# Two waits of the transformer tower's TensorE on all four masked score blocks instead of some

## The chip, the cores and the metric

One core of a Trainium2 chip runs the whole program in one launch. The metric is the device time in microseconds, the median of the runs shown. The engines are TensorE (PE, with its weight loads as PEld), VectorE (DVE), ScalarE (ACT), GpSimd (POOL) and SyncE (SP, which issues DMAs). Each works through its own queue in order, and they meet at semaphores only.

## What is computed

2048 tokens (16 tiles of 128) pass through a two-layer tower of width 256: an embedding lookup, a linear attention that is evaluated per tile, a quantised linear layer, a second attention with random features, a feed-forward, and a mixture of eight experts beside a shared one.

```python
h = _L0_tok_ref(x, L0_tok_weight)
h = h + _L0_attn_ref(_layernorm(h, axis=-1), ...)
h = h + _L0_ffn_ref(_layernorm(h, axis=-1), ...)
h = h + _L1_attn_ref(_layernorm(h, axis=-1), ...)
h = h + _L1_ffn_ref(_layernorm(h, axis=-1), ...)
```

Two places matter here. In the first attention each tile's scores are multiplied by a causal mask, so that the running sums over a tile's earlier tokens become plain matmuls (the key and query features are elu(x) + 1, and there is no softmax):

```python
kv_cumsum = jnp.cumsum(kv, axis=1)
num = jnp.einsum('blhe,blhef->blhf', q, kv_cumsum)
```

In the second attention the query features qp are exponentials of projected queries, and meet a per-head context:

```python
out = jnp.einsum('bhnm,bhmd->bhnd', qp, ctx) / denom[..., None]
```

## The kernel before, in words

Each tile of 128 tokens goes through three groups of stages: a_ (first attention and quantised layer), b_ (second attention) and c_ (feed-forward, router, shared expert, and the scatter of the tile's rows by expert). Every engine has its own list of pairs (lag, stage), written out by hand, and `run_steps` walks it: in step u a stage with lag n works on tile u - n. So one step of about 33 us holds stages of up to seven tiles, and with T = 16 tiles there are 22 steps. Behind them comes a second phase: the rows sorted by expert are loaded back, and 23 tiles go through their experts' weights in twelve rounds.

PSUM has eight banks, `ps[:, 0]` to `ps[:, 7]`, and each is used by several stages in turn. A stage that writes a bank waits until the bank's last reader is through. These waits are written by `after(engine, semaphore, count)` (lines 239 to 242).

Around the change:

- `a_s` (lag 1, line 1069) writes the scores of tile u - 1 into the four banks 2, 4, 3 and 5, which are `sc[0]` to `sc[3]` (line 164).
- On VectorE `a_m3`, `a_m1`, `a_m2` and `a_m0` (lines 727 to 742) multiply one bank each by the causal mask into `S_sb` and raise `scores_masked` by one. They stand in this order, with `b_cx` (a copy of the second attention's context out of PSUM, line 846) between the second and the third. The semaphore counts four for each tile, so tile t's banks are free of their reader in the order 5, 4, 3, 2.
- On TensorE `b_k` (lag 3, line 1178) writes the key features `xk` into banks 3 and 4; it is queued behind `a_s` of the same step. `b_qT` (lag 4, line 1191) transposes the query features `qf` into `qT`, banks 5 and 6, by eight 128x128 transposes. ScalarE's `b_rqT` (line 558) copies them to `qfT`, which `b_h` (line 1222) reads.
- In a step of TensorE's queue stand, from `a_s` on: a_s, a_T0, b_qk, b_qT, a_qk, c_up, b_h, b_k, b_denT, c_cn, a_num, b_dg, b_rdenT, a_den, c_dn and on to a_denT (lines 1311 to 1317).
- In a step of VectorE's queue stand around the masks: b_qs, c_o, a_vz, a_norm, a_o, a_m3, a_m1, b_cx, a_m2, a_m0, a_res, a_x, c_hid, c_res (lines 947 to 953). `c_o` waits for TensorE's second feed-forward layer, `a_x` for `a_qk`.

A helper records most matmuls, so that they share line 1031, and pairs of transposes share line 1036; the tile names tell them apart.

Of the kernel before, what the change touches and what calls it, by code (L numbers as in the profile page):

```python
# [30 lines left out]
def bass_lm_tower(nc, idx, table, w_qk0, w_v0, w_out0, cb, w_qk1, w_v1, w_out1, proj, w_ff1, w_ff2,  # L31
# [3 lines left out]
    T = idx.shape[1]  # L35
# [19 lines left out]
    with ExitStack() as ctx:  # L55
# [171 lines left out]
        def flat(v):  # L227
            return v.rearrange("p a n -> p (a n)")
# [10 lines left out]
        def after(engine, name, count):  # L239

            if count > 0:
                engine.wait_ge(S[name], count)
# [786 lines left out]
        def _(pe):  # L1029
# [112 lines left out]
            def features(banks, first_chunk):  # L1142

                for c in range(KD):
                    for g in range(2):
                        rows_of = slice(64 * g, 64 * g + 64)
                        ins = matmul(banks[:, g, c * 4 * M:(c + 1) * 4 * M],
                                     qkB[rows_of, first_chunk + c, :], proj_sb[rows_of, :], True, True)
                return ins
# [28 lines left out]
            def b_k(t):  # L1178

                if t == 0:  # L1180
                    pe.wait_ge(S["weights_scaled"], 3)
                pe.wait_ge(S["qk1_ready"], t * 4 + 4)
                after(pe, "scores_masked", (min(t + 2, T - 1)) * 4 + 3)
                features(xk, KD).then_inc(S["xk_psum"], 1)

            def b_q(t):
# [3 lines left out]

            def b_qT(t):
                pe.wait_ge(S["qfeat_ready"], t + 1)
                after(pe, "scores_masked", (min(t + 3, T - 1)) * 4 + 1)
                after(pe, "src0T_ready", min(t + 4, T - 1) + 1)
                for pair in range(PAIRS):
                    ins = pe.transpose(flat(qT)[:, pair * P:pair * P + P], flat(qf[:])[:, pair * P:(pair + 1) * P], id_sb[:])  # L1196
                ins.then_inc(S["qT_psum"], 1)
# [108 lines left out]
            def c_dn(t):  # L1306
# [5 lines left out]
                (4, b_kmB), (3, a_ffn), (1, a_v), (5, c_T5), (4, b_q), (5, c_fa), (2, a_rdenT), (5, c_fb),  # L1312
                (4, b_ctx0), (5, c_f1), (4, b_ctx1), (5, c_f2), (2, a_out), (4, b_ctx2), (3, b_T3), (4, b_ctx3),
                (1, a_s), (0, a_T0), (3, b_qk), (4, b_qT), (0, a_qk), (6, c_up), (4, b_h), (3, b_k), (4, b_denT),
                (6, c_cn), (1, a_num), (3, b_dg), (4, b_rdenT), (1, a_den), (6, c_dn), (2, a_T2), (3, b_kmT),
                (4, b_out), (3, b_dgT), (5, c_T6), (3, b_v), (5, c_lo), (5, c_ga), (1, a_denT),
# [105 lines left out]
```

## Time and profile before

| what | value |
| --- | --- |
| median of 3 runs | 761.06 us (759.9 to 762.45) |
| the profiled execution's own time | 762.45 us |
| its span | 760.6 us |
| TensorE busy / weight loads busy | 687.8 us (90%) / 562.5 us (74%) |
| VectorE busy | 478.2 us (63%) |
| ScalarE, GpSimd busy | 273.7 us (36%), 224.6 us (30%) |
| mean granted TensorE clock | 0.964 of full speed |

The profiled execution was 1.85 us longer than its span, and 1.4 us above the median. The stages of the 22 steps take about the first 580 us of the span, and the expert phase the last 160 us; between them TensorE stands still while the last expert weights arrive. In the rows, a line of the timeline merges neighbouring instructions of one form: `x8` after the tiles is how many.

### The profile page before, as it was taken

The numbers are of one execution on the slowest core, as the hardware profiler recorded it, in microseconds if no ns is written. First come the engines' busy times: TensorE is split into PE (matmuls) and PEld (weight loads), VectorE is DVE, ScalarE is ACT, GpSimd is POOL, SyncE is SP. The second block draws the span as 40 slices with busy tenths as digits, with TensorE's granted clock in tenths as the row PEclk, the third lists the DMA queues.
The fourth block names the chain that finished last, engine by engine and source line by source line (L and its number), as shares of the span: only waits on it lengthen the run. The fifth ranks groups of instructions, "written<-read, shape, count | busy, mean of one in ns | idle before, by whom it ended". The sixth has DMA issues, their size and how long they took to land.

```text
span 760.6 us, 15276 instructions
## 1 busy us (share of the span) xinstructions
PE 687.8 (90%) x5738; PEld 562.5 (74%) x5739; DVE 478.2 (63%) x1186; ACT 273.7 (36%) x664; POOL 224.6 (30%) x387
## 2 busy tenths in 40 slices
PE   4749999999999999999999999999983199999995
PEld 3527888898988889898888988888873056565653
DVE  2549887877787787778878778776656022223231
ACT  1114454353544435354443535345420012222220
POOL 4443423334232433423243332342224111211111
PEclk9959999999999999999999999999998589999999
DMA  8950000000000000000000000000047502112110
GB/s 267 383 230 1 2 2 1 16 1 16 1 16 1 16 15 2 15 2 15 2 15 16 1 16 2 15 15 1 16 155 263 104 25 62 60 47 63 62 55 18
DMA packets 14911, 38.29 MB, mean 50 GB/s; under 512 B 3195, under 2 KB 9472, under 8 KB 13440
## 3 DMA queue, kind: packets, MB, share of 16 engines
q1 hardware_dynamic: 11056, 26.91, 10.3%
q0 software_dynamic: 3792, 10.51, 4.5%
q8 instruction: 43, 0.70, 0.4%
q14 instruction: 20, 0.16, 0.1%
HBM read 28.74 MB, written 9.58 MB: 50 GB/s over the span
## 4 chain that ended last, share of the span: by engine, by line
PE 86%; POOL 4%; ACT 3%; issue 2%; DVE 2%; DMA 2%; POOLq 0%; SPq 0%; DVEq 0%; ACTq 0%
PE ps L1031 78%; PE ps L1036 5%; POOL H L364 2%; PE ps L1196 2%; DMA sorted_rows<-pads,pad_slots 1%; POOL sorted_rows L461 1%; ACT qkA L634 1%; ACT yTB L624 1%; PE ps L1325 0%; DMA yB<-sorted_rows 0%; POOL rstd L384 0%; ACT kf L548 0%; DVE xA L699 0%; PE ps L1169 0%; PE ps L1163 0%
## 5 line engine op out<-in xcount | busy, mean ns | idle before, releaser
L383 POOL TENSOR_TENSOR var_eps<-mv,ln_eps 128x1 f32<-128x1 f32 x112 | 24.1, 215 | 361.6 <-DVE mv L659 361.6
L1031 PE MATMUL ps<-yTC,we 128*128 128x128 f32 x1024 | 127.1, 278 | 0.5 <-ACT yTC L577 0.5
L1031 PEld LDWEIGHTS ps<-yTC,we 128*128 128x128 f32 x1024 | 119.1, 192 | 5.7 <-issue 5.0
L1031 PE MATMUL ps<-we,yTA 128*128 128x256 f32 (+1 forms) x288 | 98.8, 483 | 3.6 <-DVE yTA L754 1.9
L1031 PEld LDWEIGHTS ps<-we,yTA 128*128 128x128 f32 x288 | 56.2, 202 | 29.3 <-issue 21.3
L1031 PE MATMUL ps<-we,yTB 128*128 128x256 f32 (+1 forms) x216 | 72.4, 466 | 0.0
L384 POOL TENSOR_TENSOR rstd<-var_eps,pow_half 128x1 f32<-128x1 f32 x112 | 69.4, 620 | 8.8
L1031 PE MATMUL ps<-we,ffT 128*128 128x256 f32 x256 | 62.0, 386 | 0.0
L1031 PEld LDWEIGHTS ps<-we,yTB 128*128 128x128 f32 x216 | 38.7, 190 | 23.5 <-issue 21.3
L470 POOL DMA_INDIRECT out<-tmpA,home x12 | 11.8, 985 | 133.7 <-DVE tmpA L1020 133.7
L1031 PEld LDWEIGHTS ps<-we,ffT 128*128 128x128 f32 x256 | 46.3, 190 | 5.0
L724 DVE TENSOR_TENSOR S_sb<-ps,causal_sb 128x512 f32<-128x512 f32 x64 | 40.5, 674 | 0.7 <-PE ps L1031 0.7
L1011 DVE SCALAR_TENSOR_TENSOR kf<-kf,ps 128x512 f32<-128x512 f32 x12 | 8.3, 688 | 46.6 <-ACT kf L629 46.6
L1031 PEld LDWEIGHTS ps<-voB,kf 128*128 128x128 f32 x256 | 35.8, 191 | 2.1 <-DVE kf L844 0.5
L1031 PE MATMUL ps<-voB,kf 128*128 128x64 f32 x256 | 36.2, 265 | 0.2 <-DVE kf L844 0.2
L1031 PE MATMUL ps<-proj_sb,qkB 64*128 64x256 f32 x256 | 36.3, 402 | 0.0
L1031 PE MATMUL ps<-yTA,we 128*128 128x128 f32 x256 | 34.7, 294 | 1.6 <-ACT yTA L488 1.6
L1031 PEld LDWEIGHTS ps<-yTA,we 128*128 128x128 f32 x256 | 32.9, 208 | 2.4 <-ACT yTA L488 1.4
L658 DVE BATCH_NORM_STATS2 stats<-H 128x6 f32<-128x256 f32 x64 | 27.1, 424 | 10.9 <-DMA H<-table,idx_sb 9.2
L1036 PE MATMUL ps<-id_sb,yA 128*128 128x128 f32 x64 | 13.8, 299 | 21.7 <-DVE yA L663 21.7
L1031 PE MATMUL ps<-we,hT 128*128 128x256 f32 x128 | 31.6, 390 | 1.6 <-DVE hT L938 1.6
L577 ACT ACTIVATE yTC<-ps 128x256 f32<-128x256 f32 x16 | 6.1, 384 | 73.7 <-PE ps L1036 73.7
(199 smaller groups left out, 1366.8 us busy)
## 6 DMA issues: line engine op xcount, KB each, us to landing
we<-w_experts SPq DMA_DIRECT2D x8, 1536.0 KB, 13.4
home<-sorted_rows SPq DMA_DIRECT2D x23, 128.5 KB, 2.1
we<-w_ff SPq DMA_DIRECT2D x2, 1024.0 KB, 7.8
rows_sb<-rows SPq DMA_DIRECT2D x1, 1664.0 KB, 7.6
yA<-sorted_rows SPq DMA_DIRECT2D x12, 128.0 KB, 2.1
yB<-sorted_rows SPq DMA_DIRECT2D x11, 128.0 KB, 2.1
we<-w_qk SPq DMA_DIRECT2D x2, 512.0 KB, 4.3
we<-w_v SPq DMA_DIRECT2D x2, 256.0 KB, 4.3
```

Of the source, the lines that this page charges most:

```text
L364: pool.indirect_dma_start(out=H[:, t, :], out_offset=None, in_=table, in_offset=bass.IndirectOffsetOnAxis(ap=idx_sb[:, t:t + 1], axis=0)). ...
L383: link(pool.tensor_tensor(var_eps[:, k:k + 1], mv[:, k, 1:2], ln_eps[:], ALU.add))
L384: pool.tensor_tensor(rstd[:, k:k + 1], var_eps[:, k:k + 1], pow_half[:], ALU.pow).then_inc(S[f"rstd{k}_ready"], 1)
L461: pool.indirect_dma_start(out=sorted_dram, in_=pads[:], in_offset=None, out_offset=bass.IndirectOffsetOnAxis(ap=pad_slots[:, e:e + 1], axis=0)
L470: pool.indirect_dma_start(out=tokens_out, in_=ey[s], in_offset=None, out_offset=bass.IndirectOffsetOnAxis(ap=home[s][:, D:D + 1].bitcast(U ...
L624: act.activation(flat(xT[s]), banks_of[s][0][:, 0:D], ACT.Copy).then_inc(S["xT_ready"], 1)
L658: link(dve.bn_stats(stats[:, k], src))
L724: dve.tensor_tensor(S_sb[:, b], by4(sc[b]), causal_sb[:].unsqueeze(1).broadcast_to([P, 4, P]), ALU.mult).then_inc(S["scores_masked"], 1)
L1011: dve.scalar_tensor_tensor(out=eg2[s], in0=eg1[s], scalar=1.0, in1=banks_of[s][1], op0=ALU.add, op1=ALU.mult).then_inc(S["eg_ready"], 1)
L1031: return pe.matmul(o, a, b, start=start, stop=stop)
L1036: ins = pe.transpose(dst[:, c * P:(c + 1) * P], src[:, c * P:(c + 1) * P], id_sb[:])
L1196: ins = pe.transpose(flat(qT)[:, pair * P:pair * P + P], flat(qf[:])[:, pair * P:(pair + 1) * P], id_sb[:])
```

## The change

Two counts in TensorE's queue are raised. `b_k` waited for three of the four masks of tile t + 2, and now waits for all four. `b_qT` waited for the first of the four masks of tile t + 3, and now waits for all four. For the last tiles `min(..., T - 1)` names tile 15. No instruction is added, removed or moved, on any engine.

```diff
@@ b_k
                 if t == 0:
                     pe.wait_ge(S["weights_scaled"], 3)
                 pe.wait_ge(S["qk1_ready"], t * 4 + 4)
-                after(pe, "scores_masked", (min(t + 2, T - 1)) * 4 + 3)
+                after(pe, "scores_masked", (min(t + 2, T - 1)) * 4 + 4)
                 features(xk, KD).then_inc(S["xk_psum"], 1)
@@ b_qT
                 pe.wait_ge(S["qfeat_ready"], t + 1)
-                after(pe, "scores_masked", (min(t + 3, T - 1)) * 4 + 1)
+                after(pe, "scores_masked", (min(t + 3, T - 1)) * 4 + 4)
                 after(pe, "src0T_ready", min(t + 4, T - 1) + 1)
```

## Rows read from the trace of the kernel before

**Rows 1.** Page, the chain that ended last, by engine.
```profile
PE 86%; POOL 4%; ACT 3%; issue 2%; DVE 2%; DMA 2%; POOLq 0%; SPq 0%; DVEq 0%; ACTq 0%
```

**Rows 2.** Windows: stretch, length, then busy us of PE, PEld, DVE, ACT, POOL; clock.
```profile
75.00:470.00 395.00, 395.00 (x3934) 349.61 (x3930) 318.45 (x800) 178.06 (x448) 132.37 (x239) 1.00 0.02 8
```

**Rows 3.** Waits of the weight loads, 75 to 470 us: total, times, longest.
```profile
PEld ps L1031 <- issue: 15.1, 73, 0.3
PEld ps L1036 <- issue: 8.4, 26, 0.3
PEld ps L1036 <- ACT rdenTB L568: 2.4, 12, 0.2
```

**Rows 4.** Timeline around b_qT of one step (start, us, engine, line, tiles).
```profile
295.72 0.42 DVE L882 TENSOR_TENSOR tmpC<-ps,preC 128x256 f32<-128x256 f32 x1 [1.84 <-PE ps L1031]
...
299.04 0.38 ACT L488 ACTIVATE yTA<-ps 128x256 f32<-128x256 f32 x1
...
299.48 1.27 DVE L724 TENSOR_TENSOR S_sb<-ps,causal_sb 128x512 f32<-128x512 f32 x2
...
300.52 0.91 PEld L1196 LDWEIGHTS ps<-id_sb,qf 128*128 128x128 f32 x8
300.63 1.04 PE L1196 MATMUL ps<-id_sb,qf 128*128 128x128 f32 x8
300.68 0.40 DVE L849 COPY ctxbd<-ps 64x256 f32<-64x256 f32 x1
...
301.01 1.27 DVE L724 TENSOR_TENSOR S_sb<-ps,causal_sb 128x512 f32<-128x512 f32 x2
```

**Rows 5.** Timeline: the same place in tile 0's step and tile 12's.
```profile
77.71 0.91 PEld L1196 LDWEIGHTS ps<-id_sb,qf 128*128 128x128 f32 x8
...
78.19 1.27 DVE L724 TENSOR_TENSOR S_sb<-ps,causal_sb 128x512 f32<-128x512 f32 x2
...
466.41 0.91 PEld L1196 LDWEIGHTS ps<-id_sb,qf 128*128 128x128 f32 x8
...
466.75 1.27 DVE L724 TENSOR_TENSOR S_sb<-ps,causal_sb 128x512 f32<-128x512 f32 x2
```

**Rows 6.** Timeline: where TensorE did wait for VectorE, in two other places.
```profile
30.63 2.48 DVE L724 TENSOR_TENSOR S_sb<-ps,causal_sb 128x512 f32<-128x512 f32 x4
...
33.22 0.84 PEld L1031 LDWEIGHTS ps<-S_sb,vz 128*32 128x32 f32 x32 [0.39 <-issue]
...
642.29 0.69 DVE L1015 SCALAR_TENSOR_TENSOR sqB<-qf,ps 128x512 f32<-128x512 f32 x1 [0.47 <-PE ps L1031]
...
643.03 0.42 PEld L1345 LDWEIGHTS ps<-id_sb,sqB 128*128 128x128 f32 x4 [0.21 <-DVE sqB L1015]
643.03 0.66 PE L1345 MATMUL ps<-id_sb,sqB 128*128 128x128 f32 x4
```

**Rows 7.** Timeline behind b_qT: who reads it, and who waits there.
```profile
301.84 1.04 ACT L560 ACTIVATE qfT<-ps 128x1024 f32<-128x1024 f32 x1
...
303.49 0.69 DVE L699 TENSOR_TENSOR xA<-ps,cols_sb 128x512 f32<-128x512 f32 x1
...
305.17 1.08 PE L1031 MATMUL ps<-qfT,ctxbd 128*32 128x128 f32 x32
...
306.18 1.13 PE L1031 MATMUL ps<-proj_sb,qkB 64*128 64x256 f32 x8
```

**Rows 8.** Timeline of a_qk (16 matmuls): low clock, then full clock.
```profile
19.50 3.55 PE L1031 MATMUL ps<-yTA,we 128*128 128x128 f32 x16 [0.47 <-ACT yTA L488]
...
301.50 1.95 PE L1031 MATMUL ps<-yTA,we 128*128 128x128 f32 x16
```

**Rows 9.** Windows: the clock before and in the slow a_qk of rows 8.
```profile
15.00:20.00 5.00, 2.95 (x24) 1.69 (x23) 3.68 (x9) 1.91 (x4) 0.74 (x2) 0.98 1.04 366
20.00:25.00 5.00, 5.00 (x79) 4.51 (x77) 2.77 (x6) 0.63 (x1) 0.00 (x0) 0.68 1.01 410
```

**Rows 10.** SyncE's waits of the whole span: what releases the expert weights.
```profile
SPq L288 <- PE ps L1031: 533.3, 1, 533.3
```

## The prediction, written before the changed kernel was run

> **What bounds the kernel now.** I read the chain of work that ended last first. TensorE holds 86% of it [rows 1], so the question is how much of TensorE's time in the 22 steps is work. The windows answer it: from 75 to 470 us TensorE's matmuls are recorded as busy for 395.00 of 395.00 us at a granted clock of 1.00, VectorE for 318, ScalarE for 178 [rows 2]. An end of a matmul is modelled, so a full row is not yet proof. The waits of the weight loads are the second look: in those 395 us, which are about 12 steps, they stood idle 15.1 + 8.4 us for nothing but issue and 2.4 us for ScalarE, and for VectorE hardly at all [rows 3]. TensorE is the bound of the steps, and every other engine has room behind it. VectorE shows this room in every step: before the second feed-forward layer's result arrives at `c_o` (line 882) it waits 1.84 us for TensorE [rows 4].
>
> From this it follows how a wait has to be costed: time for which TensorE stands still in its queue is added to the end, unless TensorE was going to wait later anyway for something that has not moved.
>
> **The wait of b_k.** It now asks for the fourth mask of tile t + 2 as well. In the step shown that mask ends at 301.01 + 1.27 = 302.28 us [rows 4], and the key features of `b_k` start at 306.18 [rows 7], 3.90 us later. So this wait has long been met when the queue comes to it. Its cost is nothing; the cover is `a_qk`, `c_up` and `b_h`, which stand between. Without them it would cost the same pause that I work out next for `b_qT`, and since `b_qT` stands ahead of `b_k` and asks for the same mask, `b_k` is covered by it twice.
>
> **The wait of b_qT.** Before, it needs one mask. The two first masks start at 299.48 and take 1.27 us together, so the first is through by about 300.1, and the weight loads of the transposes start at 300.52, in the flow of `b_qk` ahead of them, with no idle time in their row [rows 4]. Its third wait, `src0T_ready`, was met at 299.04 + 0.38 = 299.42 [rows 4]. Then come on VectorE the copy `b_cx` (300.68) and the last two masks, from 301.01 to 302.28 [rows 4]. All of VectorE's work from `c_o` to that point is one unbroken run, so nothing in it can come sooner. With the change TensorE can't start the transposes before 302.28 plus the time that a semaphore takes from VectorE's end to TensorE's start.
>
> That handover is not shown at this place, since TensorE didn't wait there. Two others show it. After the four masks of an early tile (30.63 + 2.48 = 33.11) the weight loads that need them start at 33.22: 0.11 us. In the expert phase they start at 643.03 after an operation that ended at 642.29 + 0.69 = 642.98: 0.05 us [rows 6]. I take 0.11, since that is the same mask instruction and a matmul with more than one wait, as here.
>
> - The pause in this step: 302.28 + 0.11 - 300.52 = 1.87 us, with 0.05 in place of 0.11 it is 1.81.
> - Tile 0's step: 78.19 + 1.27 + 0.11 - 77.71 = 1.86 us [rows 5]. The eleven steps between repeat the pattern within 0.02 us.
> - Tile 12's step: 466.75 + 1.27 + 0.11 - 466.41 = 1.72 us [rows 5]; in that step the first stages have no tile left.
> - Tiles 13, 14 and 15 ask for tile 15's masks, which were made in tile 12's step: nothing.
>
> The sum is 12 x 1.87 + 1.72 = 24.2 us.
>
> Seen by the matmuls' starts it is a little less. In the flow a matmul starts 0.11 us behind its weight load (300.63 against 300.52 [rows 4]); after a real wait both started at 643.03 [rows 6]. By these the pause would be 302.39 - 300.63 = 1.76 us and the sum about 22.7. The Trainium skill, "TensorE: Matmul & The Clock Gate", Step-by-step, says that TensorE pulls weight loads ahead of running matmuls; by that rule the first load after a pause has nothing to hide behind, which speaks for 1.87 rather than 1.76. The two rows of the expert phase don't settle it, since a recorded start says nothing of when the result is out.
>
> **What stands behind the wait, and what is late next.** TensorE's queue is in order, so `a_qk`, `c_up`, `b_h`, `b_k` and all that follows shift by the pause. ScalarE's copy `qfT` starts at 301.84 and is through at 302.88, while its reader `b_h` starts at 305.17 [rows 7]: 2.29 us of room, and since copy and reader shift alike, the room stays. VectorE now reaches `a_x` early and waits there: it started at 303.49, straight behind `a_qk` [rows 7], so it moves by the whole pause, and with it everything that VectorE does afterwards. At the next `c_o` VectorE waits for TensorE again, as before. So the next tile finds the same picture, shifted, and makes the same pause.
>
> The end shifts too: SyncE holds the later expert weights back until TensorE is through with layer work of the last tile (it waited 533.3 us in one piece [rows 10]), so the stop ahead of the expert phase isn't shortened by a later arrival of TensorE.
>
> Against the profiled execution's own time: 762.45 + 24.2 = 786.7 us. That execution was 1.4 us above the median of the runs; against the median it is 761.06 + 24.2 = 785.3 us, and that is my forecast.
>
> **Unknown sizes, and their bounds.** Below: a paused TensorE might find its queue better filled afterwards and lose less to issue. The weight loads lost (15.1 + 8.4) / 12 = 1.96 us a step to issue [rows 3]. If a quarter of that came back in each of 13 steps, 6.4 us would be saved: 779. Above: behind the wait the queue restarts empty, and might pay one more gap of the kind that these rows show, 0.3 us at the longest [rows 3]: 13 x 0.3 = 3.9, so 789. The nearest rows are those after a real wait, where four transposes followed each other at once (0.42 us of weight loads for four [rows 6], against 0.91 for eight in the flow [rows 4]), so I take neither.
>
> **Rivals.**
>
> *All comes back out of the issue gaps.* This is the case that ends at no loss. Each step loses 1.96 us to issue, a hair more than the pause, so if those gaps are there because TensorE's instruction queue runs dry behind the small matmuls, and the pause let it fill up, the step would stay as long as it was: 13 x (1.87 - 1.96) = -1.2 us, about 760. It decides for this rival if more than nine tenths of the gaps vanish. Against it: the gaps sit at about eight places spread over the step, (73 + 26) / 12 [rows 3], most of them far from `b_qT`, and an instruction that waits holds up what is behind it. For the whole I give 3%, and for a part between a quarter and all (762 to 779) 6%.
>
> *The pause makes itself shorter.* VectorE has 1.84 us of idle time ahead of `c_o` [rows 4]. If the pause let it start the run from `c_o` to the masks that much sooner relative to TensorE, the second pause would be 1.87 - 1.84 = 0.03, and the total would be some 2 us: 763. But `c_o` waits for TensorE's own result, which moves with the pause. It decides for this rival only if that releaser is wrongly named. 3%.
>
> *The clock falls.* An early `a_qk` took 3.55 us where the usual one takes 1.95 [rows 8]; the granted clock averaged 0.68 in its neighbourhood, behind a stretch in which TensorE was busy for 2.95 of 5 us [rows 9]. If each pause brought such a spell of 1.2 GHz on `a_qk`, it would cost 3.55 - 1.95 = 1.60 us more a step: 13 x 1.6 = 21, so about 806. Against it: the low spell followed a stretch with two fifths of idle time, and here it is 1.9 us in 35, between dense work. [...] 4%.
>
> *The wait is already met*, so the change does nothing: for `b_k` I hold just that. For `b_qT` the rows of all 13 steps contradict it. 1%, at 761.
>
> **How the numbers follow.** The forecast with its bounds, 779 to 790, gets 81%. The rest: a larger part given back 6%, all given back 3%, the pause shortening itself 3%, no effect 1%, clock 4%, and 2% for something above 790 that I don't see. The likeliest is 785.3. The range of 779 to 790 already holds 8 in 10, so it needn't reach further. A measurement of this kernel tells about 0.3%, 2.3 us, from no change. The cases at 760 to 763 hold 7%, of which I give 1% to faster by more than that and 6% to within it; slower gets 93%.
>
> **What the changed kernel's profile should show.** In the waits, a new row of weight loads at line 1196 released by the mask at line 724, 13 times, 1.8 us on average, 23 to 24 us in total. `b_k` without such a row. VectorE idle ahead of `xA` (line 699) by 1.7 us or so in each of 13 steps. The mean distance from one `b_qT` to the next, from tile 0 to tile 12, at 34.3 us where it was (466.41 - 77.71) / 12 = 32.4 [rows 5]. `c_o` still 1.84 us behind TensorE. Clock 1.00 in all steps. Issue gaps at line 1031 and 1036 still some 1.96 us a step. The forecast is wrong if the pause is there but the step doesn't grow by as much; the issue gaps and VectorE's wait ahead of `c_o` would then say who gave it back.

## The result, and the profile after

| | before | after |
| --- | --- | --- |
| median | 760.95 us (759.9 to 762.45, 4 runs) | 784.1 us (782.88 to 784.55, 4 runs) |
| ratio | | 1.030, 95% interval 1.028 to 1.0321 |
| profiled execution, its span | 762.45 us, 760.6 us | 782.66 us, 780.8 us |

The change costs 23 us, 3.0%. The forecast was 785.3 in a range of 779 to 790.

The chain that ended last, by engine, on the page of the changed kernel [rows 1]:

```profile
PE 83%; issue 6%; DVE 3%; ACT 3%; DMA 2%; POOL 2%; POOLq 0%; DVEq 0%; SPq 0%; ACTq 0%
```

TensorE's share fell from 86% to 83% and issue rose from 2% to 6%. The window that was full before [rows 2] now reads:

```profile
75.00:470.00 395.00, 375.90 (x3741) 330.84 (x3739) 301.51 (x762) 167.95 (x419) 125.65 (x227) 1.00 0.02 7
```

TensorE is idle for 19.1 us of it, at a granted clock of 1.00. The waits of the weight loads in the same window [rows 3] say where:

```profile
PEld ps L1196 <- issue: 21.0, 12, 1.8
PEld ps L1031 <- issue: 14.1, 69, 0.3
PEld ps L1036 <- issue: 8.0, 25, 0.3
PEld ps L1036 <- ACT rdenTB L568: 2.4, 12, 0.2
```

One row is new, the transposes of `b_qT` at line 1196: twelve pauses in this window, thirteen and 22.6 us in the whole span. It is booked on issue and not on the mask. The other rows are what they were; they are a little smaller because the window now holds fewer steps. One such step in the timeline [rows 4, 7]:

```profile
307.05 0.42 DVE L882 TENSOR_TENSOR tmpC<-ps,preC 128x256 f32<-128x256 f32 x1 [1.84 <-PE ps L1031]
...
310.81 1.28 DVE L724 TENSOR_TENSOR S_sb<-ps,causal_sb 128x512 f32<-128x512 f32 x2
...
312.00 0.41 DVE L849 COPY ctxbd<-ps 64x256 f32<-64x256 f32 x1
...
312.34 1.27 DVE L724 TENSOR_TENSOR S_sb<-ps,causal_sb 128x512 f32<-128x512 f32 x2
...
313.68 0.86 PEld L1196 LDWEIGHTS ps<-id_sb,qf 128*128 128x128 f32 x8 [1.75 <-issue]
313.71 1.07 PE L1196 MATMUL ps<-id_sb,qf 128*128 128x128 f32 x8 [1.59 <-issue]
...
314.61 1.95 PE L1031 MATMUL ps<-yTA,we 128*128 128x128 f32 x16
...
314.81 1.02 ACT L560 ACTIVATE qfT<-ps 128x1024 f32<-128x1024 f32 x1 [1.52 <-PE ps L1196]
...
316.60 0.69 DVE L699 TENSOR_TENSOR xA<-ps,cols_sb 128x512 f32<-128x512 f32 x1 [1.92 <-PE ps L1031]
```

The fourth mask ends at 312.34 + 1.27 = 313.61 and the weight loads start at 313.68, 0.07 us later. From the first mask to the loads it is 313.68 - 310.81 = 2.87 us, where it was 300.52 - 299.48 = 1.04 [rows 4]. `c_o` at line 882 waits its 1.84 us for TensorE as before, so VectorE's run to the masks starts at the same place relative to TensorE and makes the same pause again. `xA` at line 699 now waits 1.92 us.

### The profile page after: what moved, and what is told of

It is laid out like the page before. It is cut to its first block, busy times and chain, and to the rows that moved or that the text cites. A ratio compares the mean times of both kernels' runs of the same rounds, so it can differ in the third digit from the quotient of the medians.

```text
span 780.8 us, 15276 instructions
## 1 busy us (share of the span) xinstructions
PE 691.7 (89%) x5738; PEld 562.8 (72%) x5739; DVE 478.2 (61%) x1186; ACT 275.1 (35%) x664; POOL 224.5 (29%) x387
## 4 chain that ended last, share of the span: by engine, by line
PE 83%; issue 6%; DVE 3%; ACT 3%; DMA 2%; POOL 2%; POOLq 0%; DVEq 0%; SPq 0%; ACTq 0%
PE ps L1031 75%; PE ps L1036 5%; PE ps L1196 2%; DMA sorted_rows<-pads,pad_slots 1%; POOL sorted_rows L461 1%; ACT qkA L634 1%; DVE S_sb L724 1%; ACT yTB L624 1%; PE ps L1325 0%; DMA H<-table,idx_sb 0%; DVE stats L658 0%; DMA yA<-sorted_rows 0%; ACT kf L548 0%; PE ps L1169 0%; PE ps L1105 0%
## 5 line engine op out<-in xcount | busy, mean ns | idle before, releaser
L1196 PE MATMUL ps<-id_sb,qf 128*128 128x128 f32 x128 | 17.0, 276 | 20.5 <-issue 20.5
```

## The experiments

Each was compared with the kernel before in runs on the same chip; ratios are to that kernel, with 95% intervals. They are grouped by question. Diffs are against the changed kernel or the kernel before, as said.

### Which of the two waits costs?

**e1_qT_only** (against before):

```diff
@@ b_qT
-                after(pe, "scores_masked", (min(t + 3, T - 1)) * 4 + 1)
+                after(pe, "scores_masked", (min(t + 3, T - 1)) * 4 + 4)
```

> Only b_qT's wait is raised, to all four masks; b_k keeps its old count. Theory (the pause at b_qT is the whole effect, 12 x 1.78 + 1.6 = 23.0 us, from the changed kernel's trace): 784, the same 1.030 of the kernel before as with both edits, and the same 13 idle stretches of 1.6 to 1.76 us ahead of the transposes' weight loads. Rival (both waits share the loss, since b_k also stands behind the fourth mask): clearly less than 784, for instance 772 for an even split.

Measured: 783.89 us against 759.73, ratio 1.0305 (1.028 to 1.0331). Line 1196 has the same 13 pauses, 22.6 us.

**e2_k_only** (against before):

```diff
@@ b_k
-                after(pe, "scores_masked", (min(t + 2, T - 1)) * 4 + 3)
+                after(pe, "scores_masked", (min(t + 2, T - 1)) * 4 + 4)
```

> Only b_k's wait is raised, from three masks to four; b_qT keeps its old count. Theory: the fourth mask ends 3.9 us before b_k starts, so nothing changes: 761, ratio 1.000 with an interval that holds 1, no idle stretch ahead of the transposes. Rival (the loss is shared): 765 or more. A second rival, that any change of the waits moves the start and the expert phase by a microsecond or so: 759 to 763 with a ratio off 1 by up to 0.002.

Measured: 759.79 us against 759.73, ratio 0.9993 (0.9981 to 1.0005), and no wait at line 1196. In its window TensorE is practically full again:

```profile
75.00:470.00 395.00, 394.71 (x3910) 349.34 (x3914) 318.64 (x801) 178.49 (x448) 131.80 (x238) 1.00 0.02 8
```

So the whole loss is `b_qT`'s, and `b_k`'s stronger wait is free where it stands. The idea of a shared loss falls.

### Does the loss follow the length of the pause?

**e3_qT_two** and **e4_qT_three** (against before): `b_qT` waits for two masks, or three.

```diff
@@ b_qT
-                after(pe, "scores_masked", (min(t + 3, T - 1)) * 4 + 1)
+                after(pe, "scores_masked", (min(t + 3, T - 1)) * 4 + 2)
```

> b_qT waits for two masks instead of one (b_k as before). The second mask ends at 300.75 in the step shown of the kernel before, the transposes' loads started at 300.52; with 0.07 us of handover and 0.05 us regained behind the wait, as the changed kernel shows them, the pause is 0.25 us a step. Theory: 761 + 13 x 0.25 = 764, ratio 1.004. Rival (a short pause is hidden by the slack of TensorE's queue, which holds work ahead): 761, ratio 1.000, and the loss begins only beyond some length.

> b_qT waits for three masks (b_k as before). The third ends at about 301.01 + 0.67 = 301.68; the pause by the same sum is 301.68 + 0.07 - 300.52 - 0.05 = 1.18 us a step. Theory: 761 + 13 x 1.18 = 776, ratio 1.020. Rival (what costs is not the length of the wait but that the queue runs empty at all, a fixed price for each stop): as much as four masks, 784, and two masks cost nearly as much.

Measured: two masks 764.87 us, ratio 1.006 (1.0038 to 1.0083); three masks 775.32 us, ratio 1.0189 (1.0165 to 1.0213), both against 759.73. Their rows in the waits of the weight loads, 77 to 500 us, first of e3_qT_two:

```profile
PEld ps L1196 <- issue: 2.7, 12, 0.2
```

and of e4_qT_three:

```profile
PEld ps L1196 <- issue: 14.8, 13, 1.2
```

With one mask in place of the others the kernel loses nothing, with two 5 us, with three 16, with four 24. The idle time recorded is 0, 2.7, 14.8 and 22.6 us. The loss grows with the time at which the awaited mask ends. None of the lengths tried is free, and there is no fixed price for a stop. For two masks the measured loss lies 2 us above the row and above the 3.3 us that I had expected. The interval (2.9 to 6.3 us) takes in the 3.3, and in the trace the way from the first `b_qT` to the thirteenth is 470.64 - 78.96 = 391.7 us against 466.41 - 77.71 = 388.7 [rows 5], 3.0 us in twelve steps, as forecast.

**e7_masks_first** (against after), on VectorE:

```diff
-                (1, a_m3), (1, a_m1), (4, b_cx), (1, a_m2), (1, a_m0), (2, a_res),
+                (1, a_m3), (1, a_m1), (1, a_m2), (1, a_m0), (4, b_cx), (2, a_res),
```

> The changed waits, with VectorE's b_cx behind the fourth mask instead of between the second and the third. The fourth mask then ends 0.3 us sooner (four masks in a row took 2.48 us in an early tile, against 2.80 from the first's start to the last's end with b_cx between). Theory (the pause is as long as VectorE's run): 12 x 0.32 + 0.3 = 4 us less than the changed kernel, 780, ratio 1.025. Rival (the pause has a fixed part, or what is gained at the masks is lost at b_h, which waits for b_cx): 784, ratio 1.030.

Measured: 781.81 us against 760.78, ratio 1.0276 (1.0253 to 1.0299). My 780 (1.025) lies at the lower edge of the interval, and the rival's 1.030 just above its upper one. The trace is clearer than the medians: the pauses sum to 18.3 us where the changed kernel has 22.6, and from the first `b_qT` to the thirteenth it is 487.68 - 81.67 = 406.0 us against 488.35 - 78.37 = 410.0. The steps gave back the 4 us; the first `b_qT` came 3.3 us later in this execution than in the changed kernel's. Part of that is the clock at the start of the program: from 58 to 62 us it was granted at 0.58 of full speed here and at 1.00 there.

**e12_more_work** (against before): no wait is changed; the eight transposes are made twice.

```diff
@@ b_qT
                 for pair in range(PAIRS):
                     ins = pe.transpose(flat(qT)[:, pair * P:pair * P + P], ...)
+                for pair in range(PAIRS):
+                    ins = pe.transpose(flat(qT)[:, pair * P:pair * P + P], ...)
```

> The kernel before, with b_qT's eight transposes made twice: 0.87 us more work for TensorE in each of 16 steps, no wait changed. Theory (TensorE has no slack in the steps, work or pause): 761 + 16 x 0.87 = 775, ratio 1.018; in the last steps up to 1 us may be covered. Rival (part of each step's length is set by another engine, so that the pause of the changed kernel would have been partly a new wait and not time of TensorE): under 770.

Measured: 774.15 us against 759.97, ratio 1.0196 (1.0173 to 1.022), 14.2 us for 13.9 forecast. Work in TensorE's queue costs what it lasts, as the pause does. TensorE has no slack in the steps.

### Is it the wait, or its place in the queue?

**e5_swap_after** (against after) and **e6_swap_before** (the same exchange against before), on TensorE:

```diff
-                (1, a_s), (0, a_T0), (3, b_qk), (4, b_qT), (0, a_qk), (6, c_up), ...
+                (1, a_s), (0, a_T0), (3, b_qk), (0, a_qk), (4, b_qT), (6, c_up), ...
```

> The changed waits, and in TensorE's hand-written order a_qk now stands ahead of b_qT instead of behind it. a_qk takes 1.79 us of the queue, which is the length of the pause (1.78 in the changed kernel). Theory (the pause costs only because nothing that could run is queued ahead of the wait): the transposes' weight loads start at about the end of the fourth mask plus 0.07, the pause is 0.05 us or less, and the time is 761 to 762, ratio 1.000 to 1.002. Rival (b_qT moved later delays the copy qfT and b_h, which has 2.29 us of room in the kernel before, of which the move uses 1.8): if the room is gone, a new wait ahead of b_h of up to 1 us a step, 765 to 774.

> The waits of the kernel before, with the same exchange of a_qk and b_qT. Theory: TensorE is the bound and has the same work, so 761, ratio 1.000; it is the base for the run with the changed waits in this order, from which it should not differ by more than 1 us. Rival (VectorE gets a_x sooner and TensorE gains from it later, or b_h waits for the copy): a ratio off 1 by more than 0.003 either way.

Measured: 772.96 us with the changed waits (ratio 1.0163, 1.0147 to 1.018) and 772.82 with those of before (1.016, 1.014 to 1.018), against 760.78. Two things follow. In this order the medians show no cost of the stronger waits, 0.1 us between the two; in the trace of e5_swap_after twelve of the thirteen pauses are gone, and one of 1.6 us is left in the thirteenth step, where `a_qk` has no tile and so covers nothing. And the exchange itself costs 12 us, which I had not foreseen. The waits of the matmuls in e6_swap_before, 77 to 480 us, name the cause:

```profile
PE ps L1031 <- DVE ctxbd L849: 5.2, 12, 0.4
PE ps L1031 <- ACT qfT L560: 2.4, 2, 1.2
```

and its timeline shows one of the twelve:

```profile
308.21 1.27 DVE L724 TENSOR_TENSOR S_sb<-ps,causal_sb 128x512 f32<-128x512 f32 x2
...
309.40 0.40 DVE L849 COPY ctxbd<-ps 64x256 f32<-64x256 f32 x1
...
309.92 1.86 PEld L1031 LDWEIGHTS ps<-yTA,we 128*128 128x128 f32 x16 [0.60 <-issue]
```

`a_qk` writes bank 0, which `b_cx` (line 849) reads in the same step. Where `a_qk` stood before, that copy had ended in time: 300.68 + 0.40 = 301.08, with `a_qk`'s matmuls from 301.50 [rows 4, 8]. Moved ahead, it comes upon the copy: a period of 33.89 us (343.84 - 309.95, by `a_qk` of two neighbouring steps) in place of 33.21 (332.69 - 299.48, by the masks of the kernel before), so 0.67 us a step. In steps 4 and 5, which have no `c_up`, `b_h` now finds the copy `qfT` unfinished, 1.2 us each: this is the room that I had reckoned at 2.29 us, and `c_up` was most of it. Together that is 12 x 0.67 + 2 x 1.2 = 10.4 of the 12 us; the rest is not located.

**e9_swap_copy_first** (against e5_swap_after) moves the obstacle as well, on VectorE:

```diff
-                (1, a_m3), (1, a_m1), (4, b_cx), (1, a_m2), (1, a_m0), (2, a_res),
+                (4, b_cx), (1, a_m3), (1, a_m1), (1, a_m2), (1, a_m0), (2, a_res),
```

> The changed waits, a_qk ahead of b_qT on TensorE, and on VectorE the copy b_cx ahead of the four masks. In the run with the exchange alone a_qk came upon a wait of its own, for b_cx (bank 0 of PSUM), 0.67 us a step; with b_cx first that copy ends at about 299.9 where a_qk starts at 300.5, and the fourth mask ends where it did. Theory (a wait costs only what is not covered by work queued ahead of it): no pause at a_qk and none at b_qT in eleven or twelve steps; what stays is b_h's wait for the copy qfT in the two steps that have no c_up (1.3 us each) and 1.6 us in the last masked step: 761 + 4 = 765, ratio 1.006. Rival (moving b_qT later costs by itself): 773 as with the exchange alone.

Measured: 763.93 us against 759.97, ratio 1.0047 (1.0034 to 1.006). The loss of 23 us is down to 4, with the strong waits in place. What is left is what was forecast; the waits of the matmuls, 77 to 500 us:

```profile
PE ps L1031 <- ACT qfT L560: 2.4, 2, 1.2
PE ps L1196 <- issue: 1.4, 1, 1.4
```

**e10_up_first** (against after), on TensorE, puts other work ahead of the wait:

```diff
-                (1, a_s), (0, a_T0), (3, b_qk), (4, b_qT), (0, a_qk), (6, c_up), (4, b_h), ...
+                (1, a_s), (0, a_T0), (3, b_qk), (6, c_up), (4, b_qT), (0, a_qk), (4, b_h), ...
```

> The changed waits, VectorE as before, and on TensorE c_up (1.88 us) moved from behind a_qk to ahead of b_qT. Theory: the pause vanishes in the eleven masked steps that have a c_up and stays in the two that have none (steps 4 and 5): 761 + 2 x 1.78 = 765, ratio 1.005. Rival (a_qk now comes 1.8 us later, a_x with it, and VectorE, which waits only 1.17 us ahead of c_hid, falls behind by 0.5 us or more a step): 770 to 773, with new waits of TensorE for VectorE or ScalarE near b_rdenT.

Measured: 769.95 us against 759.97, ratio 1.0138 (1.0115 to 1.0161), so 10 us and not 5. My rival gave the right size with the wrong cause. VectorE doesn't fall behind: its `xA` still waits 1.93 us for TensorE, and a full step is 33.28 us long (339.85 - 306.57) against 33.21. The waits of the matmuls, 77 to 620 us:

```profile
PE ps L1031 <- ACT qfT L560: 4.8, 4, 1.2
PE ps L1196 <- issue: 3.2, 2, 1.6
```

The two pauses are those of steps 4 and 5. The four waits for `qfT` are in steps 16 to 19, where `a_qk` has no tile any more and `b_h` stands straight behind `b_qT`. By the weight loads that is 2 x 1.75 + 4 x 1.4 = 9.1 us. I had looked at the full steps and at the first ones, and not at the last. Neither order beats the kernel before.

### What does a longer pause do?

**e8_longer** (against after):

```diff
@@ b_qT
                 after(pe, "scores_masked", (min(t + 3, T - 1)) * 4 + 4)
+                after(pe, "var2_ready", min(t + 2, T - 1) + 1)
```

> The changed waits, and b_qT also waits for the statistics that a_res makes behind the masks (var2_ready of tile t + 2). In the kernel before these are ready at 303.16 + 0.18 = 303.34, 1.06 us after the fourth mask. Theory (every microsecond of pause is paid in full): a pause of 1.78 + 1.06 = 2.84 us in twelve steps, some 2.7 in the thirteenth and 0.3 in a fourteenth, 761 + 37 = 798, ratio 1.049, at a granted clock of 1.00 in the steps. Rival (the clock falls when the pause grows): over 810, with the clock below 1.00 in windows of the steps. Rival (the engines behind give part of it back): under 794.

Measured: 819.43 us against 760.78, ratio 1.0776 (1.0745 to 1.0807), 58.7 us more than before. The pauses alone, by the waits of its whole span, are

```profile
PEld ps L1197 <- issue: 39.8, 14, 3.0
```

so 19 us have come on top of them. The timeline of one step shows where:

```profile
296.08 1.94 PE L1197 MATMUL ps<-id_sb,qf 128*128 128x128 f32 x8 [2.81 <-DVE mv L659]
297.81 2.46 PE L1031 MATMUL ps<-yTA,we 128*128 128x128 f32 x16
300.11 1.95 PE L1031 MATMUL ps<-yTC,we 128*128 128x128 f32 x16
```

and windows over it (TensorE busy is the second number, the clock the last but two):

```profile
290.00:295.00 5.00, 3.27 (x35) 2.72 (x34) 4.90 (x12) 2.91 (x8) 2.19 (x5) 1.00 0.01 3
295.00:300.00 5.00, 3.92 (x24) 3.95 (x25) 0.76 (x3) 1.54 (x2) 0.74 (x2) 0.66 0.00 0
300.00:305.00 5.00, 5.00 (x83) 4.27 (x85) 3.25 (x8) 1.21 (x2) 0.88 (x2) 1.00 0.01 2
```

With a pause of 2.97 us of the weight loads the granted clock falls to its lower level, 1.2 GHz. It does so shortly before TensorE starts again at 296.05 (0.73 of full speed on average from 295 to 296 us), stays at 0.50 from 296 to 298 and is at 1.00 again from 299. The transposes and `a_qk` take 300.11 - 296.08 = 4.03 us, where they take 316.40 - 313.71 = 2.69 in the changed kernel: 1.34 us more, in 13 steps 17 of the 19 us. A step is 37.55 us long (333.60 - 296.05, loads of line 1197), which is 4.3 more than before, and of that the pause is 2.9.

**e11b_longer_filled** (against after) has the same long wait, with matmuls in the pause:

```diff
@@ b_qT
                 pe.wait_ge(S["qfeat_ready"], t + 1)
+                after(pe, "scores_masked", (min(t + 3, T - 1)) * 4 + 1)
+                after(pe, "src0T_ready", min(t + 4, T - 1) + 1)
+                for again in range(2):
+                    for pair in range(PAIRS):
+                        pe.transpose(flat(qT)[:, pair * P:pair * P + P], ...)
                 after(pe, "scores_masked", (min(t + 3, T - 1)) * 4 + 4)
+                after(pe, "var2_ready", min(t + 2, T - 1) + 1)
```

> As the run with the longer wait (819.4 us, a pause of 2.97 us, the granted clock at 0.66 in windows behind it), but the eight transposes are made three times: twice ahead of the long wait, into the banks of qT that nobody reads then, and once behind it. So 1.74 of the 2.97 us are filled with matmuls. The wait ends when it did. Theory (the 21 us over the sum of the pauses are the slow clock behind each pause, and it falls for the idle time): clock 1.00 in the steps, 761 + 37 for the pauses + up to 5 for the filler in the three steps without a pause = 798 to 803. Rival (the excess has another cause, such as the late statistics or a VectorE that falls behind): 819 to 824 and the clock as before or not.

Measured: 801.85 us against 759.97, ratio 1.0549 (1.0531 to 1.0567), within the 798 to 803 of the theory. TensorE does 16 transposes more per tile and the program is 18 us shorter. Its waits of the weight loads, 77 to 500 us:

```profile
PEld ps L1202 <- issue: 13.4, 12, 1.1
```

and its window, with the clock at 1.00 where e8_longer has 0.95:

```profile
75.00:470.00 395.00, 384.07 (x3768) 340.11 (x3769) 292.43 (x735) 164.84 (x412) 122.94 (x221) 1.00 0.02 8
```

So the excess was the clock, and it fell for the idle time and not for the late wait, which is the same in both.

## Why the prediction was right, and where its steps missed

**TensorE as the bound.** Right. e12_more_work shows it without any wait: 14.2 us for 13.9 us of work.

**b_k's wait costs nothing.** Right: e2_k_only, 0.9993 (0.9981 to 1.0005).

**b_qT's wait, 12 x 1.87 + 1.72 = 24.2 us.** The mechanism was right and the term slightly too large. The handover is 0.07 us and not 0.11, and behind the pause some 0.05 us is regained (the loads of the eight transposes span 0.86 us where they spanned 0.91 [rows 4]). The period of a full step is 348.71 - 313.71 = 35.0 us (by the transposes of two neighbouring steps) against 33.21 before, so 1.79 us a pause. With the thirteenth at about 1.63 the sum is 23.1 us, and the medians differ by 23.15. I chose the end of the two handovers that resembled the place; the truth lay between 0.05 and 0.11, nearer the other. The mean distance from one `b_qT` to the next was forecast as 34.3 us and is (488.35 - 78.37) / 12 = 34.2.

**The same pause in every step, with nothing given back.** Right. `c_o`'s 1.84 us and the small gaps booked on issue at lines 1031 and 1036 (0.3 us at the longest) are unchanged. By that both rivals that end near 761 fall: the gaps didn't shrink, and the pause didn't shorten itself. e5_swap_after shows that a pause does go to nothing under another condition, when work stands ahead of the wait.

**What the profile would show.** Three details missed. The pause is not booked on the mask at line 724 but on issue: the releaser named is wrong for this wait, and only the times (313.61, then 313.68) tell. The thirteen pauses sum to 22.6 us, below the 23 to 24 of the forecast. And VectorE waits 1.92 us at `xA`, where I said about 1.7, in twelve steps and not thirteen, since the thirteenth has no tile left for `a_x`.

**The profiled execution's own time.** I forecast 786.7 for it by the same sum; it is 782.66, 4 us less. The pauses account for 23.1 us. Against them its first `b_qT` came 1.1 us sooner than the pause explains (78.37 - 1.75 = 76.6 against 77.71), and what follows the thirteenth lasted 780.8 - 488.35 = 292.4 us against 760.6 - 466.41 = 294.2. The first of these is the clock: it was at its lower level longer in the execution of the kernel before (0.50 of full speed from 54 to 56 us, 1.00 in the changed kernel's), and the same four matmuls took 0.95 us more there. Before, then after:

```profile
54.05 2.08 PE L1031 MATMUL ps<-we,yTA 128*128 128x256 f32 x4 [0.93 <-DVE yTA L754]
```

```profile
54.21 1.13 PE L1031 MATMUL ps<-we,yTA 128*128 128x256 f32 x4 [0.93 <-DVE yTA L754]
```

The second lies in the main around the stop ahead of the expert phase. Before, then after:

```profile
604.46 0.66 PE L1325 MATMUL ps<-id_sb,yA 128*128 128x128 f32 x2 [25.09 <-DMA yA<-sorted_rows]
```

```profile
625.65 0.66 PE L1325 MATMUL ps<-id_sb,yA 128*128 128x128 f32 x2 [24.40 <-DMA yA<-sorted_rows]
```

The start differed by several us between the experiments too (the first `b_qT` of e1_qT_only is at 81.00). This is why the sum is better held against medians.

**The stop ahead of the expert phase.** As forecast, it gave nothing of the pauses back: it is 24.4 us against 25.1, and the 0.7 us lies in how long writes took to land. But the reason that I gave names the wrong load. The rows above say that the stop ends with the sorted rows coming back, not with expert weights. In the chain that ended last these wait for GpSimd's eight writes of the padding rows, which follow the last tile's scatter, and of which the last takes 11.29 us to land before and 10.54 us after. The chain starts at TensorE's last layer work, and so it shifts with the pauses.

**The falling clock, 4%.** Didn't happen at a pause of 1.75 us: 1.00 in the window. But the danger was nearer than its 4% suggests, as e8_longer shows; I argued against it by comparing shares of idle time, and the clock fell all the same in steps with 2.97 us idle in 37.5.

**The room behind b_qT.** My 2.29 us of room for the copy `qfT` were read in a full step. The conclusion for this change stands, since copy and reader shifted together, but the room is much smaller in steps without `c_up` or `a_qk`; that cost 2.4 us in e9_swap_copy_first and more than half of e10_up_first's loss.

## What to carry to other kernels

On the engine that sets the time, a stronger wait cost here, to within 0.1 us a round, the time by which the awaited event came after the engine would have got there, as long as the clock held, and nothing where enough independent work stood ahead of it in the queue; so read both times from the timeline before touching a count. Before work is moved to cover a wait, check each semaphore that the moved piece waits for and the first and last rounds of the pipeline, where its neighbours are missing. A coarse wait, for all of a group instead of the one that guards the bank, is free only where this margin is visible.

## What the runs showed of the hardware that was not expected

A pause of 2.97 us once in 37.5 us, between dense stretches of matmuls, brought the granted clock to its lower level in all thirteen steps and cost 1.34 us more a step; the same kernel with 1.78 us of needless transposes in the pause, which leaves 1.1 us idle, kept the full clock and was 17.6 us faster (801.85 against 819.43). A pause of 1.75 us in 35 us left the clock alone. What lies between was not tried.

A semaphore from VectorE reached waiting weight loads of TensorE in 0.07 us here, between the 0.05 and 0.11 us of [rows 6]; in e6_swap_before `a_qk`'s loads came 0.12 us after the copy (309.40 + 0.40, then 309.92).
